# A front of causal attention beside the back before it: own buffers, scores in two banks, the back in one, and a new order of the steps

## The edit

The buffers that a B-batch's back and experts read (x1c, x12, gates, gT, nx2T) are grouped and doubled for odd batches; the second normalisation has its own statistics, and its output shares the buffer `at`; `resid` is dropped, and its differences are formed in `qkf`. The maxima pass uses two banks in place of three, and the whole back (av, tr, at, pr2, nh2, lg, gt) the third bank alone. B-batch 0's first transposes and its q, k and v go through bank 6. The front of a later batch waits for the exps of the one before, in place of its last step. The list of steps is a new one, also for A. Activations and what the experts compute stay as they are.

```diff
@@ the list of steps, lines where A0, A1 and A2 meet, and around B1 and B2
-A0.r1 A0.ov0 A1.r0 A1.r1 A0.ov1 A1.ov0 A1.ov1 A0.og A1.og A0.ot A1.ot A0.pr A1.pr A0.x1 A2.proj A1.x1 A2.gf B0.x1c
-A2.kt A2.pt0 A2.gp B0.nht A2.y0 A2.y1 A2.pt1 W0.w0 B0.pqk A2.dv A2.yt0 A2.yt1 A2.kty0 A2.kty1 A2.kty2 A2.ht0 A2.ht1
...
-B1.tr0 B1.tr1 M0.down2 B1.at B1.pr2 M0.down3 M0.down4 A3.ot B1.nh2 M0.down5 B1.lg M0.down6 M0.down7 M0.down8 B1.gate
-M0.down9 M0.down10 B1.gt B2.x1c M0.down11 M0.down12 B2.nht M0.down13 B2.pqk M0.down14 M0.down15 A3.pr A3.x1 B3.x1c
-M1.up0 M1.up1 M1.up2 M1.up3 M1.up4 M1.up5 M1.up6 B3.nht M1.up7 M0.end0 M1.up8 M1.up9 M1.up10 B2.sc0 B2.sc1 B2.sc2
...
+A1.ht1 A1.ht2 A0.ok1 A1.ok0 A0.softmax0 A0.softmax1 A1.ok1 W0.w1 A0.qet0 A0.qet1 A0.r0 A1.softmax0 A0.r1 A1.softmax1
+A1.qet0 A0.ov0 A0.ov1 A0.og A0.ot A0.pr A0.x1 A1.qet1 B0.x1c A2.proj A1.r0 A2.gf A1.r1 A1.ov0 B0.nht A2.kt A2.pt0
+A1.ov1 A2.gp A1.og B0.pqk A2.y0 A2.y1 A2.pt1 A2.dv A2.yt0 A1.ot A2.yt1 A1.pr A2.kty0 A2.kty1 A2.kty2 A2.ht0 A2.ht1
...
+B1.av1 B1.s9 B1.s10 B1.av2 B1.s11 M0.down3 B1.av3 B2.nht M0.down4 B1.tr0 M0.down5 B1.tr1 B2.pqk B1.at M0.down6
+M0.down7 B1.pr2 M0.down8 M0.down9 M0.down10 M0.down11 M0.down12 M0.down13 M0.down14 B1.nh2 B3.x1c M0.down15 B1.lg
+M1.up0 M1.up1 B3.nht B1.gate B2.sc0 B2.sc1 M1.up2 B2.sc2 B2.sc3 M1.up3 B2.sc4 B2.sc5 M1.up4 B2.sc6 B2.sc7 M1.up5
...
@@ buffers and banks
+        kept = [attn_lanes[0].kept, kept_of(allocator("odd", [])), attn_lanes[0].kept, attn_lanes[1].kept]
+        qk_bank = [bank[6], attn_lanes[0].bank[1], attn_lanes[0].bank[1], attn_lanes[1].bank[1]]
+        v_bank = [bank[6], attn_lanes[0].bank[0], attn_lanes[0].bank[0], attn_lanes[1].bank[0]]
@@ TensorE, nht
-                if first(b):
-                    pe.wait_ge(s_r1_ready, nth(1))
-                elif attn_before[b] is not None:
-                    pe.wait_ge(s_gt_ready, nth(attn_before[b]))
+                if attn_before[b] is not None:
+                    pe.wait_ge(S.s_p_ready, nth(attn_turn[b] - 1, 12, 12))
@@ TensorE, pqk
+                if first(b):
+                    pe.wait_ge(s_qkf_ready, nth(b))
                 for t in range(T):
-                    last = mm(tiles(S.bank[2], t), tiles(S.nxT, t), w2v[:])
+                    last = mm(tiles(v_bank[b], t), tiles(S.nxT, t), w2v[:])
@@ TensorE, sc
-                if u >= 3:
-                    pe.wait_ge(S.s_s_max, nth(attn_turn[b], 12, u - 2))
-                o = S.bank[u % 3]
+                if u >= 2:
+                    pe.wait_ge(S.s_s_max, nth(attn_turn[b], 12, u - 1))
+                o = S.bank[u % 2]
@@ TensorE, av
+                if g == 0 and attn_before[b] is not None:
+                    pe.wait_ge(s_gt_ready, nth(attn_before[b]))
@@ TensorE, tr
-                pe.wait_ge(S.s_p_ready, nth(attn_turn[b], 12, 12))
+                if t:
+                    pe.wait_ge(S.s_at_ready, nth(attn_turn[b], T, t))
+                else:
+                    pe.wait_ge(S.s_o2_ready, nth(attn_turn[b], 2, 2))
                 for g in range(G4):
-                    pe.wait_ge(S.s_o2_ready, nth(attn_turn[b], 2, g // 2 + 1))
-                    last = nc.tensor.transpose(tiles(S.bank[t], g), S.oT2[:, g, t * 128:(t + 1) * 128], ident[:])
+                    last = nc.tensor.transpose(tiles(S.bank[2], g), S.oT2[:, g, t * 128:(t + 1) * 128], ident[:])
@@ VectorE, pqk
-                own(V.tensor_tensor(S.resid[:], S.qkf[:], S.parts[:, 0], ALU.subtract))
-                V.tensor_copy(S.parts[:, 1], S.resid[:]).then_inc(S.s_parts_ready, 1)
+                own(V.tensor_tensor(S.qkf[:], S.qkf[:], S.parts[:, 0], ALU.subtract))
+                V.tensor_copy(S.parts[:, 1], S.qkf[:]).then_inc(S.s_parts_ready, 1)
```

More of the change, by code:

```diff
@@ L71 @@
[L71 to L75, removed]
@@ L86 @@
[L86 to L90, removed]
@@ new lines @@
+A1.qet0 A0.ov0 A0.ov1 A0.og A0.ot A0.pr A0.x1 A1.qet1 B0.x1c A2.proj A1.r0 A2.gf A1.r1 A1.ov0 B0.nht A2.kt A2.pt0
+A1.ov1 A2.gp A1.og B0.pqk A2.y0 A2.y1 A2.pt1 A2.dv A2.yt0 A1.ot A2.yt1 A1.pr A2.kty0 A2.kty1 A2.kty2 A2.ht0 A2.ht1
+A2.ht2 A1.x1 B0.sc0 B0.sc1 A2.ok0 B0.sc2 B0.sc3 A2.ok1 B0.sc4 B0.sc5 B0.sc6 B0.sc7 B0.sc8 B0.sc9 B0.sc10 A2.softmax0
+A2.softmax1 A2.qet0 A2.qet1 B0.sc11 A2.r0 B0.mt A2.r1 A2.ov0 A2.ov1 B0.s0 A2.og B0.s1 B0.s2 B0.s3 B0.s4 B0.av0 B0.s5
+B0.s6 W0.w2 B1.x1c B0.s7 A2.ot B0.s8 A2.pr B0.av1 B0.s9 B0.s10 B0.av2 A2.x1 B0.s11 A3.proj B0.av3 B0.tr0 B0.tr1 B0.at
@@ new lines @@
+A3.gf W0.w3 A3.kt B0.pr2 A3.pt0 B1.nht B0.nh2 A3.gp B0.lg M0.up0 M0.up1 A3.y0 A3.y1 A3.pt1 B1.pqk A3.dv A3.yt0 A3.yt1
+B0.gate M0.up2 A3.kty0 A3.kty1 A3.kty2 M0.up3 M0.up4 A3.ht0 M0.up5 A3.ht1 A3.ht2 A3.ok0 A3.ok1 A3.softmax0 A3.softmax1
+B0.gt M0.up6 M0.up7 B1.sc0 B1.sc1 A3.qet0 A3.qet1 B1.sc2 B1.sc3 M0.up8 B1.sc4 B1.sc5 M0.up9 B1.sc6 M0.up10 B1.sc7
+M0.up11 B1.sc8 B1.sc9 A3.r0 B1.sc10 B1.sc11 A3.r1 M0.up12 M0.up13 A3.ov0 B1.mt M0.up14 M0.up15 A3.ov1 A3.og B1.s0
+M0.b2 B1.s1 M0.down0 B1.s2 M0.down1 B1.s3 B1.s4 B1.av0 B1.s5 A3.ot B1.s6 M0.down2 B1.s7 A3.pr B1.s8 B2.x1c A3.x1
@@ new lines @@
+M1.down4 B2.s7 B2.s8 B2.av1 B2.s9 B2.s10 B3.sc0 B3.sc1 M1.down5 B3.sc2 B3.sc3 B2.av2 B3.sc4 B3.sc5 M1.down6 B3.sc6
+B3.sc7 M1.down7 B3.sc8 B3.sc9 M1.down8 B3.sc10 B3.sc11 M1.down9 B2.s11 M1.down10 B2.av3 B3.mt M1.down11 B2.tr0
+M1.down12 B2.tr1 M1.down13 B2.at B3.s0 B3.s1 B2.pr2 B3.s2 M1.down14 B3.s3 B3.s4 B3.av0 B3.s5 B3.s6 B2.nh2 M1.down15
+B3.s7 B3.s8 B3.av1 B3.s9 B3.s10 B2.lg B3.av2 B3.s11 M2.up0 M2.up1 M1.end0 B3.av3 M2.up2 M2.up3 B3.tr0 M2.up4 M2.up5
+B3.tr1 M2.up6 B2.gate M2.up7 B3.at M2.up8 M2.up9 B3.pr2 M2.up10 M2.up11 M1.end1 M2.up12 M2.up13 B3.nh2 M2.up14 M2.up15
@@ L94 @@
+B2.gt B3.lg M2.b2 M2.down0 M2.down1 M2.down2 M2.down3 M2.down4 M2.down5 M2.down6 M2.down7 M2.down8 M2.down9 M2.down10
+M2.down11 M2.down12 M2.down13 M2.down14 M2.down15 M3.up0 M2.end0 M2.end1 M3.up1 M3.up2 M3.up3 M3.up4 B3.gate M3.up5
+M3.up6 M3.up7 M3.up8 M3.up9 M3.up10 M3.up11 B3.gt M3.up12 M3.up13 M3.up14 M3.up15 M3.b2 M3.down0 M3.down1 M3.down2
+M3.down3 M3.down4 M3.down5 M3.down6 M3.down7 M3.down8 M3.down9 M3.down10 M3.down11 M3.down12 M3.down13 M3.down14
+M3.down15 M3.end0 M3.end1
 """
@@ L236, in gsa_lane, with kept_of @@
             return L
+        def kept_of(buf):
+            K = Lane()
+            K.x1c = buf("x1c", [128, T, 128])
+            K.x12 = buf("x12", [128, T, 128])
+            K.gates = buf("gates", [128, T, 128])
+            K.gT = buf("gT", [128, T, 128])
+            K.nx2T = buf("nx2T", [128, N])
+            return K
         def attn_lane(n, first_bank, room):
@@ L241, in attn_lane @@
             S = Lane()
+            S.kept = kept_of(buf)
+            S.bn2 = buf("bn2", [128, T, 6])
+            S.mv2 = buf("mv2", [128, T, 2])
+            S.rstd2 = buf("rstd2", [128, T])
             S.Qst = buf("Qst", [128, NH, N], BF16)
@@ L455, in pqk @@
                 if first(b):
-                    sp.wait_ge(s_attn_filled, N_ATTN_FILLED)
+                    sp.wait_ge(s_attn_filled, N_ATTN_FILLED + 1)
                 elif b == 3:
@@ L684, in nht @@
                 S = attn[b]
-                if first(b):
-                    pe.wait_ge(s_r1_ready, nth(1))
-                elif attn_before[b] is not None:
-                    pe.wait_ge(s_gt_ready, nth(attn_before[b]))
+                if attn_before[b] is not None:
+                    pe.wait_ge(S.s_p_ready, nth(attn_turn[b] - 1, 12, 12))
                 pe.wait_ge(s_nh_ready, nth(b))
                 for t in range(T):
-                    last = nc.tensor.transpose(tiles(S.bank[0], t), S.nh[:, t, :], ident[:])
+                    last = nc.tensor.transpose(tiles(v_bank[b], t), S.nh[:, t, :], ident[:])
                 last.then_inc(s_nht_ps, 1)
@@ L700, in pqk @@
                 for j in range(2):
-                    last = mm(S.bank[1][:, j * N:(j + 1) * N], w2qk[:, j, :], S.nxT[:])
+                    last = mm(qk_bank[b][:, j * N:(j + 1) * N], w2qk[:, j, :], S.nxT[:])
                 last.then_inc(s_pqk_ps, 1)
+                if first(b):
+                    pe.wait_ge(s_qkf_ready, nth(b))
                 for t in range(T):
-                    last = mm(tiles(S.bank[2], t), tiles(S.nxT, t), w2v[:])
+                    last = mm(tiles(v_bank[b], t), tiles(S.nxT, t), w2v[:])
                 last.then_inc(s_pv_ps, 1)
@@ L710, in sc @@
                 if u == 0:
+                    if first(b):
+                        pe.wait_ge(s_r1_ready, nth(1))
                     pe.wait_ge(S.s_q_stack, STACKED * (attn_turn[b] + 1))
@@ L789, in pr2 @@
                 for t in range(T):
-                    last = mm(tiles(S.bank[0], t), S.aT[:, t, :], w2o[:])
+                    last = mm(tiles(S.bank[2], t), S.aT[:, t, :], w2o[:])
                 last.then_inc(s_pr2_ps, 1)
@@ L797, in nh2 @@
                 for t in range(T):
-                    last = nc.tensor.transpose(tiles(S.bank[1], t), S.nh[:, t, :], ident[:])
+                    last = nc.tensor.transpose(tiles(S.bank[2], t), S.nh2[:, t, :], ident[:])
```

(80 more changed lines are left out.)

33 lines of the change are left out of this document (10 added, 23 removed).

## The computation

```python
def reference(x, ...):
    x = layernorm(x + gsa(x))          # A: gated slot attention, 8 heads of 16, 64 slots
    x = layernorm(x + ffn(x))          # B and M
    return x

def gsa(x):                            # per batch, a recurrence over the 256 tokens
    q, k, v = silu(x @ Wq), silu(x @ Wk), x @ Wv
    log_f = log_sigmoid(x @ Wf1 @ Wf2); s = 1 - exp(log_f)
    # hk = hk * f + k (x) s;  ok = q . hk;  qv = softmax(ok)
    # hv = hv * f + s (x) v;  ov = qv . hv
    out = rmsnorm(ov * sigmoid(x @ Wg1 @ Wg2)) * norm_w
    return out @ Wo

def ffn(x):
    nx = layernorm(x) * ln1_w + ln1_b
    q, k, v = split(nx @ Wqkv + bqkv)  # B: causal attention, 16 heads of 8
    x = x + softmax(causal(q @ k.T / sqrt(8))) @ v @ Wo + bo
    nx2 = layernorm(x) * ln2_w + ln2_b # M: 8 experts, FFN 512, the best 2 gates of each token
    gates = onehot_softmax_top2(nx2 @ gate_W)
    return x + sum_e gates[e] * (gelu(nx2 @ fc1[e].T + b1[e]) @ fc2[e].T + b2[e])
```

## The kernel as it stood

| | before |
|---|---|
| median of 3 runs | 390.52 us (390.34 to 390.83) |
| profiled execution | 390.23 us |
| span of its slowest core | 388.4 us |
| TensorE matmul busy | 319.9 us (82%) |
| VectorE busy | 201.8 us (52%) |
| ScalarE busy | 160.8 us (41%) |
| GpSimd busy | 85.8 us (22%) |
| chain that ended last | PE 56%, DVE 22%, ACT 13% |

### Profiler output for the unedited kernel

The page is one execution under the profiler, slowest core; times in us unless marked ns, Lnnn a source line. Parts: engine busy times, 40 slices in busy tenths (PEclk is TensorE's granted clock), DMA queues, the critical chain, the costliest instruction groups (busy, mean ns, idle before and its releaser), DMA issues.

```text
span 388.4 us, 6907 instructions; the slowest of 8 cores (386.8 to 388.4 us)
## 1 busy us (share of the span) xinstructions
PE 319.9 (82%) x2808; PEld 244.0 (63%) x2808; DVE 201.8 (52%) x565; ACT 160.8 (41%) x288; POOL 85.8 (22%) x127
## 2 busy tenths in 40 slices
PE   4849888764966798469999977799999999988894
PEld 3527657752643656238667767675868867975694
DVE  0444796347459624567792256729539530462043
ACT  1694121016201145647457610382541688127700
POOL 2838231346022034302110300090000100000000
PEclk9998896557889859769999999899999999999998
DMA  7100000007751000002500000340310000000000
GB/s 200 37 0 2 3 0 3 2 14 244 213 67 14 6 1 15 0 0 31 52 3 3 2 3 0 44 39 0 76 26 2 2 15 0 2 3 14 0 2 14
DMA packets 11099, 11.18 MB, mean 29 GB/s; under 512 B 892, under 2 KB 10300, under 8 KB 10812
## 3 DMA queue, kind: packets, MB, share of 16 engines
q1 hardware_dynamic: 11068, 10.74, 13.6%
HBM read 6.97 MB, written 0.52 MB: 19 GB/s over the span
## 4 chain that ended last, share of the span: by engine, by line
PE 56%; DVE 22%; ACT 13%; issue 3%; POOL 2%; DMA 2%; POOLq 0%; SPq 0%; ACTq 0%; DVEq 0%
PE ps L498 54%; ACT hx L1340 5%; DVE nmax_attn L1097 5%; DVE arena L976 1%; DMA k_proj<-in_k_proj 1%; ACT L1237 1%; DVE arena L1097 1%; DVE arena L975 1%; DVE arena L971 1%; DVE acc L1186 1%; POOL fc2s L1434 1%; POOL arena L1419 1%; DVE nh_attn L890 1%; PE ps L578 1%; DMA Qst_attn<-mT_attn 1%
## 5 line engine op out<-in xcount | busy, mean ns | idle before, releaser
L498 PE MATMUL ps<-arena 64*64 64x64 f32 (+11 forms) x890 | 59.0, 265 | 8.2 <-DVE arena L911 4.5
L1340 ACT ACTIVATE hx<-ps,fc1bs 128x256 f32<-128x256 f32 x128 | 53.2, 471 | 26.8 <-PE ps L498 26.1
L498 PE MATMUL ps<-fc2s,hx 128*128 128x128 f32 x512 | 62.2, 276 | 0.0
L498 PEld LDWEIGHTS ps<-fc2s,hx 128*128 128x128 f32 x512 | 59.8, 192 | 0.4
L498 PEld LDWEIGHTS ps<-arena 64*64 64x64 f32 (+5 forms) x890 | 41.9, 151 | 21.9 <-issue 13.4
L498 PE MATMUL ps<-nx2T_attn,fc1s 128*128 128x256 f32 x192 | 49.3, 400 | 2.8 <-DVE acc L1186 2.0
L498 PEld LDWEIGHTS ps<-nx2T_attn,fc1s 128*128 128x128 f32 x192 | 34.8, 195 | 13.3 <-ACT hx L1340 5.4
L1186 DVE SCALAR_TENSOR_TENSOR acc<-ps,gatesm,acc 128x128 f32<-128x128 f32 x64 | 21.8, 347 | 35.2 <-PE ps L498 35.1
L498 PE MATMUL ps<-k_masks 128*128 128x256 bf16 (+1 forms) x96 | 30.8, 321 | 0.0
L1300 ACT ACTIVATE pT_attn<-ps 128x512 f32<-128x512 f32 x36 | 20.4, 597 | 16.7 <-PE ps L498 16.5
L1097 DVE TENSOR_REDUCE nmax_attn<-ps 128x2 f32<-128x512 f32 (+1 forms) x36 | 22.0, 680 | 6.7 <-PE ps L498 6.6
(11 more groups left out here) (312 smaller groups left out, 521.8 us busy)
## 6 DMA issues: line engine op xcount, KB each, us to landing
fc1s<-in_fc SPq DMA_DIRECT2D x1, 2048.0 KB, 8.2
fc2s<-in_fc SPq DMA_DIRECT2D x1, 2048.0 KB, 14.7
Qst_attn<-parts_attn SPq DMA_DIRECT2D x18, 64.0 KB
Kst_attn<-parts_attn SPq DMA_DIRECT2D x18, 64.0 KB
arena<-arena SPq DMA_DIRECT2D x12, 64.0 KB
k_gates<-in_k_gates SPq DMA_DIRECT2D x1, 517.0 KB, 5.6
out_dram<-xo SPq DMA_DIRECT2D x4, 128.0 KB, 1.8
arena<-in_x_T SPq DMA_DIRECT2D x3, 128.0 KB, 2.1
```

The lines of the kernel that those rows point to most:

```text
L498: return nc.tensor.matmul(o, l, r, start=start, stop=stop, skip_group_check=onto)
L1340: last = X.activation(hx[:, e, f, :], bank[6 + (u + 1) % 2][:, k * N:(k + 1) * N], ACT.Gelu, bias=fc1bs[:, e * FC + f:e * FC + f + 1])
```

## Forecast, written ahead of the run

The prediction took the kernel as bound by the order of work on TensorE, idle 68.5 of 388.4 us. Filled waits and a higher clock gave about 11, costs 2: 390.5 - 11 + 2 = 381.5 us, range 374.5 to 388.5.

## On the chip

The kernel now needs 1.6% less time.

| | before | after |
|---|---|---|
| median of 4 runs each | 390.67 us | 384.24 us (383.42 to 385.44) |
| ratio, 95% interval | | 0.9842 [0.9818, 0.9867] |
| profiled execution | 390.23 us | 384.57 us |
| span of its slowest core | 388.4 us | 382.8 us |
| TensorE busy / idle | 319.9 / 68.5 us | 323.5 / 59.3 us |

The kernel is 6.4 us faster, inside the range and 2.7 us short of the gain that the forecast of 381.5 counted on. TensorE's idle time fell by 9.2 us, but its busy time grew by 3.6, though the work is the same but for two more spare matmuls (four in place of two). Six of the seven runs of the kernel before that stood beside the last two experiments built (the old tail, and the two banks) were slowed by a low clock on one die (406.4 to 407.9 us; the seventh took 390.75), so the two-bank kernel is compared with 390.66 us, the median of the 13 runs beside the other four.

A forecast was written before the change was run, and what follows sets the result against it.

The forecast's parts named there:

- the waits at the small VectorE chains are filled in the early part, some 7 us: TensorE idle filled: 3 to 4 of 12.1 us in 60 to 100, about 3.5 of 8.1 in 160 to 180.
- a busier TensorE raises the clock, 2 us: At 60 to 100 us, 27.9 busy us at clock 0.62 would shrink by 4.8 at 0.75; 2 counted.
- one bank remains to be filled meanwhile, so little is lost; 2 us for all costs of the structure: Two-bank maxima, 680 ns reductions, one-bank back, batch 0's q, k, v sharing bank 6: 2 us counted against the gain.
- the last stretch is worth 0.5 us, most of its idle time is the tail: Last stretch, 49 us with 10.2 idle, most of it the tail: about 0.5 us to be gained.
- The stretch of 262 to 340 us: Only 2.5 of 78 us of TensorE idle there, at full clock; nothing to be had.
- The way to the other side: Score waits between expert units in full stretches, 36 reductions at some 0.2 us, clock unchanged: about 393 us; slower 0.10.
- the pair of batch 1's back and batch 2's front: Batch 2 starts while batch 1's back is unfinished; for 240 to 262 us, about 1.5 of 3.5 idle us filled.

The follow-up runs named there:

- the old tail: Changed kernel with the old order of steps from the first expert unit of batch 2 on: 389.37 us (388.32 to 391.94).
- the two banks: Kernel before with only the score maxima through two banks in place of three: 398.95 us, median of five, beside 390.66.

## Looking back

### Why the prediction was right in its direction and range, and where its sum was wrong

**Main cause of the outcome.** Of the 6.4 us, 3.9 come from one piece of the new order: the back of attention batch 3 (output transposes, projection, second normalisation, gates) runs among the first-layer units of batch 2's experts in place of the second-layer units, and batch 3's first expert unit stands ahead of batch 2's output steps. With this piece alone, on the old banks and buffers, the kernel took 386.76 us beside 390.66; with this piece alone taken back out of the changed kernel, the stretch that holds it (first gelu of batch 2 to last of batch 3) grew from 49.5 to 53.6 us. In the first layer TensorE and ScalarE take turns: two units and their four gelus take 2.06 us, of which the gelus take 1.70, and matmuls of the back can be slipped in; that stretch grew by 0.5 us, from 16.2 to 16.7. In the second layer TensorE itself is the bound, and what it does or waits for there counts in full: that stretch shrank from 20.8 to 16.7 us. Of these 4.1, 2.6 are idle time (3.1 to 0.5 us: the waits for VectorE had been 1.7 us at the second normalisation and 1.2 at the last accumulation) and 1.5 are busy time (17.7 to 16.2). The rest of the 6.4 comes, by the traces (2.3 us on the slowest core, some 3.4 on most others), from the part between the first gelus of batches 0 and 2; no run shows which of its steps gives them.

**Step: "the waits at the small VectorE chains are filled in the early part, some 7 us".** The fill came, the gain did not. Up to the first gelu TensorE's idle time fell by 7.3 us, from 47.6 to 40.3, but its busy time rose by 7.6, from 127.2 to 134.7, and the first gelu stood at 175.0 us where it had stood at 174.8. The idle time also went elsewhere than forecast: in the whole kernel TensorE waited as long as before for the first normalisation (3.1 us) and ahead of the output transposes of the recurrent batches (5.9), and only the second normalisation held it up for less, 3.1 us in place of 5.9, of which 1.7 belong to the tail. Less idle time of an engine is no gain where its busy time grows by as much.

**Step: "a busier TensorE raises the clock, 2 us".** Wrong in sign for the early part as a whole. In the stretches that were named it did rise, from 0.62 to 0.66 between 60 and 100 us and from 0.74 to 0.83 between 160 and 180; but between 100 and 140 us it fell, from 0.91 and 0.85 (20 us each) to 0.74 and 0.64. Added up over slices of 20 us, TensorE was at 1.2 GHz for 62.0 us before its first gelu in the kernel before and for 72.1 in the changed one, the rest at 2.4. What that costs can be estimated from cores that ran the same steps at different clocks. With the piece above taken back out of the changed kernel, which leaves its early part as it is, two cores of one execution were at the lower level for 72.4 and 44.8 us and reached the first gelu at 176.3 and 164.3. That is 0.43 us for each us at the lower level, or 4.4 us for the 10.1. Two cores of the changed kernel itself, at mean clocks of 0.80 and 0.82, reached it 2.6 us apart. So some 3 to 4 us are the clock's, an estimate; the two more spare matmuls add about 1 us of busy time, and the rest of the 7.6 is not explained. The Trainium skill, in "TensorE: Matmul & The Clock Gate", section "Terms", puts the penalty at about the throttled time times (1 - K/N), where K/N is the share of the clock's pulses that are let through; at 4/8, the lower level, that is half of it. For the 27.6 us between those two cores that would be 13.8 us, an estimate by that page; the trace has 12.0, somewhat less.

**Step: "one bank remains to be filled meanwhile, so little is lost; 2 us for all costs of the structure".** The mis-sized term. The new banks and buffers under the whole old order took 402.45 us, 11.8 more than before, and the kernel before with only the maxima moved from three banks to two took 398.95, 8.3 more. With two banks and twelve score units in a row TensorE waits at every second unit of such a row, in all for 6.4 us in 15 waits where there were 1.3 in 2, and some of the cores got a lower clock besides (0.898). The new order, which puts expert or recurrent steps between pairs of score units, is what makes the structure bearable: it leaves two waits, of 2.1 and 2.8 us. From the first gelu of batch 0 to the first of batch 2 the old order on the new structure took 147.0 us, the kernel before 140.2 and the changed kernel 137.9. In the early part structure and order nearly cancel: with the old order kept in that part only, the changed kernel took 389.60 us, 5.4 more than with the new one, and its first gelu stood at 178.4 us, 3.6 behind the kernel before and 3.4 behind the changed one. Which part of the structure costs these 3.6 is not shown. At an equal clock it is not the lost bank: with two banks alone, a core whose clock was not lowered reached the first gelu at 174.6 us, as before; one whose clock was lowered reached it at 179.1, so the bank may cost these us by way of the clock.

**Step: "the last stretch is worth 0.5 us, most of its idle time is the tail".** The step that failed most. From 340 us to the end TensorE had 10.2 us of idle time, and 3.0 of them lay ahead of 352 us, among the second-layer units of batch 2; behind the last gelu nothing changed, 20.3 us with 15.0 of them busy in both kernels. The busy time of the back that stood among TensorE-bound units was not counted at all. Together the piece was worth 3.9. The stretch of 262 to 340 us was called closed since TensorE was busy there; its last 9 us belonged to this piece.

**The way to the other side** was that score units among expert units would stretch the full stretches, at 0.2 us for each of 36 reductions (there are 48; the 12 of attention batch 3 have another tile name and so another line of the profile). It did not come: from the first gelu of batch 0 to the first of batch 2 the kernel took 137.9 us in place of 140.2. What gave these 2.3 us was not tried by itself. It was hardly the pair of batch 1's back and batch 2's front that the forecast named: between 240 and 262 us TensorE's idle time rose from 3.5 to 6.1 us, 2.8 of them in one wait for the maxima.

In all: forecast -9.0, measured -6.4 by the medians and -5.6 by the slowest cores of the two profiles, which are +0.2 from the early part, where 9 us had been expected, -2.3 from the middle and -3.6 from the tail. Direction and mechanism (less idle time of TensorE, 68.5 to 59.3 us) were forecast; that the time fell inside the range is in part luck, as the gain came from places that had been given 2 us.

### What to carry to other kernels

Put a chain of small steps beside work in which the engine that it needs has room, not beside work that this engine bounds: there its waits and its busy time both count in full. Try the new order on the old buffers first: here 3.9 of 6.4 us needed no new structure, and the structure alone cost 11.8 us. Where an engine's clock moves, count busy time and idle time together between the same landmarks, as filled idle time may come back as stretched busy time.

### What the runs showed of the hardware

Cores of one chip that ran the same instructions in the same execution differed in granted clock (0.80 and 0.86) and by 12.0 us at the same landmark. The kernel's time is that of the slowest core, so the lead of the faster cores is lost: in that profile the cores' spans went from 374.8 to 388.1 us. With the score maxima in two banks in place of three, one to five cores had a mean clock of 0.898 in each of five executions, where the kernel before had none below 0.906 in its executions of 389.3 to 393.1 us.
